# Clearing the edge sums on two engines, fourteen weight loads on another queue, and a reordered start of the node stage

## The diff under test

Four things are changed. `zT` is cleared in five memsets instead of one: two by GpSimd, two by VectorE ahead of its first statistics, and one by VectorE after the weights are scaled. The fourteen later weight loads are issued by SyncE, behind its own loads and ahead of the stores of y, instead of by ScalarE. VectorE normalizes the first five node tiles ahead of the second statistics. The square root of the sizes is taken after tile 22 in place of tile 24, and TensorE's small matmuls between the node and edge stages come in another order.

```diff
@@ sync
             sp.dma_start(ea_sb[:], ea).then_inc(S["edges_in"], 16)
+            sp.wait_ge(S["fc1_zero"], 1)
+            for to, of in ((fc1_sb[0:8, :], fc1[0:8, 0:MUL]), (fc2_sb[:], fc2), (wys[:, :, 1, :], w_s), (wqkv[:], w_qkv), (gpre[:], g_pre),
+                           (wz[:], w_z), (memkt[:], mem_kt), (memk[:], mem_k), (memv[:, 0:HD], mem_v), (wout[:], w_out),
+                           (bout_b[:], b_out.partition_broadcast(P)), (gout_b[:], g_out.partition_broadcast(P)),
+                           (gatew[:], gate_w), (gateb_b[:], gate_b.partition_broadcast(P))):
+                sp.dma_start(to, of).then_inc(S["later_in"], 16)
@@ gpsimd
-            nc.gpsimd.memset(zT[:, 0:4], 0.0).then_inc(S["zeroed"], 1)
-
-            pool.wait_ge(S["zeroed"], 1)
+            nc.gpsimd.memset(zT[:, 0:2], 0.0).then_inc(S["zeroed"], 1)
+            nc.gpsimd.memset(zT[:, 2, 0:1500], 0.0).then_inc(S["zeroed"], 1)
+
+            pool.wait_ge(S["zeroed"], 5)
@@ scalar
-            act.wait_ge(S["fc1_zero"], 1)
-            for to, of in (... the same fourteen ...):
-                act.dma_start(to, of).then_inc(S["later_in"], 16)
...
-            act.wait_ge(S["size_ready"], 1)
-            A.activation(n_norm, n_size, ACT.Sqrt, scale=float(D)).then_inc(S["norm_ready"], 1)
+                if t == NT - 3:
+                    act.wait_ge(S["size_ready"], 1)
+                    A.activation(n_norm, n_size, ACT.Sqrt, scale=float(D)).then_inc(S["norm_ready"], 1)
@@ vector
             V.memset(zeros[:], 0.0).then_inc(S["zeros_ready"], 1)
+            V.memset(zT[:, 2, 1500:NZ], 0.0).then_inc(S["zeroed"], 1)
+            V.memset(zT[:, 3, 0:1000], 0.0).then_inc(S["zeroed"], 1)
...
-            for g in range(NODE_TURNS):
+            normalized(0)
+            statistics(1)
+            for g in range(1, NODE_TURNS):
                 if g + 1 < NODE_TURNS:
                     statistics(g + 1)
                 normalized(g)
...
+            V.memset(zT[:, 3, 1000:NZ], 0.0).then_inc(S["zeroed"], 1)
             dve.wait_ge(S["edges_in"], 48)
...
-            dve.wait_ge(S["zeroed"], 1)
+            dve.wait_ge(S["zeroed"], 5)
@@ tensor
-            pe.wait_ge(S["consts_in"], 16)
-            ... first_ps matmul, wait for later_in, gsum_ps matmuls (moved below)
...
+            pe.wait_ge(S["later_in"], 16 * 14)
+            hidden(0)
+            pe.wait_ge(S["consts_in"], 16)
+            pe.wait_ge(S["first_row"], 1)
+            ... first_ps matmul, gsum_ps matmuls
+            pe.wait_ge(S["scaled"], 1)
+            pe.wait_ge(S["y_sb"], NT)
+            weights(0)
             pe.wait_ge(S["strays_sum"], 1)
             T.matmul(ps[0:1, 6, 0:1], flag_f[:, 0:1], ones[:, 0:1], start=True, stop=True).then_inc(S["flag_ps"], 1)
-            hidden(0)
-            pe.wait_ge(S["scaled"], 1)
+            q_input_transposes(0)
             pe.wait_ge(S["flag_ready"], 1)
-            weights(0)
-            q_input_transposes(0)
```

More of the change, by code:

```diff
@@ L1284, in node_slot @@
                     attention(p - OM_SLOT)
+            pe.wait_ge(S["later_in"], 16 * 14)
+            hidden(0)
+            pe.wait_ge(S["consts_in"], 16)
+            pe.wait_ge(S["first_row"], 1)
+            T.matmul(ps[:, 7, 0:EG], ones[0:1, :], first_f, start=True, stop=True).then_inc(S["first_ps"], 1)
+            for k in range(2):
+                last = T.matmul(ps[:, 5, 0:E], ones, gatew[:, k, :], start=(k == 0), stop=(k == 1))
+            last.then_inc(S["gsum_ps"], 1)
+            pe.wait_ge(S["scaled"], 1)
+            pe.wait_ge(S["y_sb"], NT)
+            weights(0)
             pe.wait_ge(S["strays_sum"], 1)
             T.matmul(ps[0:1, 6, 0:1], flag_f[:, 0:1], ones[:, 0:1], start=True, stop=True).then_inc(S["flag_ps"], 1)
-            hidden(0)
-            pe.wait_ge(S["scaled"], 1)
+            q_input_transposes(0)
             pe.wait_ge(S["flag_ready"], 1)
-            weights(0)
-            q_input_transposes(0)
             flag = pe.value_load(flag_i[0:1, 0:1], min_val=0, max_val=ET * P)
```

## What the kernel has to compute

```python
xn = _layernorm(x, axis=-1)
# graph convolution: y = lin1(xn) * a, gathered by edge source, weighted, summed by edge target
h = silu(edge_scalars @ fc_w1 / sqrt(NES)) * SILU_NORM
w = h @ fc_w2 / sqrt(FCN)
mids = products(w, y[edge_src], edge_attr)
agg = segment_sum(mids, edge_dst)
x = x + gnn(xn, agg) + linear_attention(xn)
# experts: argmax of a gate, capacity C, two matmuls with relu
x = x + ffn(_layernorm(x, axis=-1))
```

## The kernel as it stood

| | |
|---|---|
| median of 3 runs | 900.79 us (900.33 to 901.37) |
| the profiled execution's own time | 902.87 us |
| its span | 900.9 us |
| TensorE busy | 828.1 us (92%) |
| VectorE busy | 609.1 us (68%) |
| GpSimd busy | 507.4 us (56%) |
| ScalarE busy | 263.7 us (29%) |
| mean granted TensorE clock | 0.962 of full |

### Profiler output for the unedited kernel

The page is one execution under the profiler, slowest core; times in us unless marked ns, Lnnn a source line. Parts: engine busy times, 40 slices in busy tenths (PEclk is TensorE's granted clock), DMA queues, the critical chain, the costliest instruction groups (busy, mean ns, idle before and its releaser), DMA issues. The chain is left out here.

```text
span 900.9 us, 25340 instructions
## 1 busy us (share of the span) xinstructions
PE 828.1 (92%) x9783; PEld 585.6 (65%) x9783; DVE 609.1 (68%) x1711; ACT 263.7 (29%) x637; POOL 507.4 (56%) x510
## 2 busy tenths in 40 slices
PE   5799999999999878999999999889979999999994
PEld 5566677666676656776656566679537766677663
DVE  8787788878888888887788788665205434554334
ACT  3633233322333144322333332064211122111220
POOL 4277777777777777777777777304523321332311
PEclk9899999999999999999999999995979999999997
DMA  9435564333333333333333333334322433434200
GB/s 309 143 108 157 163 163 132 104 109 108 109 105 110 111 106 108 106 109 109 108 107 108 106 111 107 103 140 155 133 93 71 153 133 105 146 95 142 73 13 9
DMA packets 51155, 105.45 MB, mean 117 GB/s; under 512 B 12721, under 2 KB 32716, under 8 KB 48994
## 3 DMA queue, kind: packets, MB, share of 16 engines
q0 software_dynamic: 24240, 63.37, 24.5%
q1 hardware_dynamic: 24642, 39.20, 13.2%
q10 hardware_dynamic: 2160, 1.35, 0.5%
HBM read 88.48 MB, written 17.90 MB: 118 GB/s over the span
## 5 line engine op out<-in xcount | busy, mean ns | idle before, releaser
L398 POOL DMA_INDIRECT w_sb<-y_dram,idx_sb x416 | 406.6, 977 | 153.8 <-issue 124.0
L768 DVE TENSOR_TENSOR region<-ps,w_sb 128x384 f32<-128x384 f32 x416 | 210.8, 549 | 0.0
L1200 PE MATMUL ps<-work,region 128*64 128x24 f32 x2496 | 201.1, 216 | 0.0
L1202 PE MATMUL ps<-work,region 128*64 128x24 f32 x2496 | 198.6, 212 | 0.0
L1202 PEld LDWEIGHTS ps<-work,region 128*64 128x64 f32 x2496 | 180.4, 138 | 0.0
L1200 PEld LDWEIGHTS ps<-work,region 128*64 128x64 f32 x2496 | 179.3, 138 | 0.0
L1197 PE MATMUL ps<-work,region 128*64 128x24 f32 x832 | 117.5, 220 | 36.3 <-DVE region L768 34.9
L764 DVE TENSOR_TENSOR region<-ps,w_sb 128x256 f32<-128x256 f32 x208 | 87.6, 421 | 80.1 <-DMA w_sb<-y_dram,idx_sb 76.8
L1198 PE MATMUL ps<-work,region 128*64 128x72 f32 x832 | 135.9, 245 | 0.0
L1197 PEld LDWEIGHTS ps<-work,region 128*64 128x64 f32 x832 | 81.2, 137 | 82.2 <-DVE region L768 61.5
L1174 PE MATMUL ps<-fc_sb,h_sb 64*128 64x256 f32 x832 | 123.0, 416 | 0.6 <-ACT h_sb L512 0.6
(11 more groups left out here) (190 smaller groups left out, 1085.0 us busy)
## 6 DMA issues: line engine op xcount, KB each, us to landing
w_sb<-in_w SPq DMA_DIRECT2D x8, 1024.0 KB, 4.7
zT<-in_w SPq DMA_DIRECT2D x8, 1024.0 KB, 4.9
w_sb<-y_dram,idx_sb POOLq DMA_INDIRECT x416
resid<-in_x SPq DMA_DIRECT2D x5, 640.0 KB, 9.6
y_dram<-region SPq DMA_DIRECT2D x25, 128.0 KB, 2.1
out<-resid SPq DMA_DIRECT2D x5, 640.0 KB, 4.0
buf_dram<-zeros SPq DMA_DIRECT2D x8, 387.0 KB, 3.6
zT<-buf_dram SPq DMA_DIRECT2D x8, 387.0 KB, 5.2
```

Of the source, the lines that this page charges most:

```text
L398: pool.indirect_dma_start(xg[:, k, j, :], None, y_dram[:], bass.IndirectOffsetOnAxis(ap=idx_sb[:, g, j:j + 1], axis=0)).then_inc(rows_in[k ...
L768: last = V.tensor_tensor(prod[:, b, j, 128:512].rearrange("p (c a u) -> p c a u", c=3, a=2), bc(w[:, j, 128:256].rearrange("p (a u) -> p a ...
L1200: T.matmul(bank[0:64, c - 1], prod[:, b, j, c * P:c * P + 64], m[:, 0], start=False, stop=(j == GT - 1 and c == 3), skip_group_check=True)
L1202: last = T.matmul(bank[64:128, 3], prod[:, b, j, c * P + 64:(c + 1) * P], m[:, c], start=False, stop=(j == GT - 1 and c == 3), skip_group_ ...
```

## Expected

The prediction took GpSimd's back-to-back gathers to pace the kernel, so time follows the first gather; the removed stall of about 4 us, less about 0.3 us of waiting, takes 3.7 us off 900.8: 897.1 us, range 895.4 to 899.2.

## Measured

New time over old: 0.9954, so close to no change.

The changed kernel takes 897.09 us (median of 8 runs, 894.41 to 899.51), the kernel before on the same occasions 900.58 us (8 runs). The ratio is 0.9954, 95% interval 0.9938 to 0.9970: 4.1 us less, between 2.7 and 5.6. The profiled execution took 898.15 us, its span 896.4 us (902.87 and 900.9 before).

A forecast was written before the change was run, and what follows sets the result against it.

The forecast's parts named there:

- Main cause: Node stage start: VectorE's 128x5 operation (4.06 us) seems held by GpSimd's memset; ending that near 7.5 us removes about 4 us.
- The gathers carry the time: Edge stage: 416 GpSimd gathers of 977 ns run back to back, so the time follows the first, at 38.97 us.
- VectorE's third memset: Between node and edge stages: this 2 us memset lies beside the gathers, which run up to four groups ahead.
- Only the stall counts from tile 5 on: Node stage: tile 5 still needs two more statistics, so gains the removed stall less about 0.3 us; ScalarE keeps 0.84 us per tile.
- Normalizing first starts TensorE some 6 us sooner: Node stage start: normalizing ahead of the second statistics starts TensorE some 6 us sooner, but only for five tiles.
- The feared slower case: SyncE's fourteen issues delay y's last store by 6.6 us; first gather 2.9 us later, 903.7 us; slower by over 0.2%: 0.05.
- The size: Whole kernel: first gather about 3.7 us earlier, near 35.3 us, and the same 3.7 us off the time.

## Review

### Why the prediction was right, and where a step missed

The prediction was 897.1 us, in a range of 895.4 to 899.2; measured were 897.09 us.

**Main cause.** VectorE's operation on 128x5 elements, which ends the first statistics, had been held until GpSimd's 10.90 us memset was over: it took 4.06 us and ended at 11.67, the memset at 11.65. With part of the clearing given to VectorE, GpSimd is done at 7.53 and the operation takes 0.17 us. The split clearing alone, put into the kernel before, took 896.01 us where the kernel before took 900.17 (ratio 0.9959), as much as the whole change (0.9954). A memset lengthened to end at 14.35 held the operation for 6.95 us, until 14.38, and the kernel took 903.31 us. The Trainium skill, page "SBUF — State Buffer", section "Who interferes with whom", says that a VectorE tensor_scalar, copy or cast in a two-port mode and a GpSimd instruction exclude each other for a whole instruction, and that VectorE operations outside those modes, with at most one input from SBUF (the on-chip memory), are free of it. These traces agree with both: the 128x5 tensor_scalar waited, while VectorE's memset of 1000 columns took 0.89 us and its five statistics 1.73 us beside GpSimd's memset.

**The gathers carry the time.** The step said that 416 gathers run back to back, so that the time follows the first one. Right: the first moved by 3.46 us (38.97 to 35.51), the end of the last by 3.54 us, and over all kernels run the first gather and the time go broadly together:

| kernel | first gather, us | ratio to before |
|---|---|---|
| before | 38.97 | 1 |
| changed | 35.51 | 0.9954 |
| split clearing alone | 35.41 | 0.9959 |
| changed, but zT cleared in one memset | 41.80 | 1.0028 |
| changed, but loads on ScalarE | 38.05 | 0.9994 |
| before, with a longer memset | 42.32 | 1.0045 |
| changed, second square root moved back | 35.97 | 0.9966 |
| the same, with 4 warm-up matmuls | 35.49 | 0.9968 |

The last two ran on a second chip, and their intervals (0.9947 to 0.9987) overlap that of the changed kernel, so their times do not tell them apart from it. VectorE's third memset was forecast to lie beside the gathers. It ran from 29.54 to 31.47, ahead of the first one, behind VectorE's last normalization and before the end of the last tile's scaling (32.90), so it held nothing up.

**Only the stall counts from tile 5 on: right for VectorE, but not for ScalarE.** The step said that tile 5, the first of VectorE's second turn of five tiles, needs two more statistics ahead of its normalization in either order, so that it gains the stall less 0.3 us, and that ScalarE's pace of 0.84 us a tile stays. VectorE's part was right: 18.41 became 14.62, 3.79 us. But ScalarE in the changed kernel did not wait for it. In the kernel before, ScalarE copied tiles 5, 10 and 15 each 0.94 us after VectorE had begun to normalize that turn of five, so VectorE's turns of 4.16 us set the pace. In the changed kernel that distance was 1.61, 1.50 and 1.19 us: ScalarE ran behind VectorE, at its own 0.79 us a tile between tiles 5 and 15. So its gain was 2.78 us at the first copy, 3.12 at tile 5, 3.54 at tile 15 and 3.47 at the last tile. Two limits met here within 0.1 us, TensorE's warm-up ahead of the first copy and VectorE's turns behind the shortened stall. With the square root moved back and the warm-up cut to 4 matmuls, the first copy came a further 2.9 us sooner; ScalarE then waited for VectorE again (0.94 to 0.95 us at tiles 5, 10 and 15), copied tile 15 at 24.06 instead of 24.12, and the first gather did not move (35.49). The prediction had only the second of these limits, and that the first cost no more than 0.3 us was luck.

**"Normalizing first starts TensorE some 6 us sooner": this step missed.** VectorE's first normalization did come 6.10 us sooner, but TensorE's first transposes only 2.73 us (14.72 to 11.99) and ScalarE's first copy 2.78 us. I had looked at the producer and at none of the consumers' own queues. TensorE was in its own warm-up (matmuls at the start whose results nobody uses) until about 12.0, and ScalarE had the square root of the second five tiles in its program ahead of the first copy; that one had to wait for the second statistics, now behind the normalization. The warm-up was the limit: the first copy came 0.49 us after the first transposes here (11.99, 12.48), and 0.48 us after them with the square root moved out of its way (11.26, 11.74). It did little harm to the sum, since ScalarE had caught up with VectorE's turns almost fully by tile 15. So the early normalization brought nothing: the kernel with the split alone starts ScalarE's copies at 12.26 and the gathers at 35.41, the changed one at 12.48 and 35.51. Without the moved loads it even costs: with the fourteen loads back on ScalarE, that engine loads its table until 10.38, the second statistics end late, and the first gather comes at 38.05 (ratio 0.9994).

**The stores behind the fourteen loads.** The feared slower case, in which all of SyncE's issue time falls on the last store, did not come. SyncE was through the loads at 16.77 (estimated 18), and the last store led to the first gather 2.61 us after ScalarE's last tile, against 2.60 before.

**The size.** The first gather was forecast at 35.3 and came at 35.51. The 0.2 us are what ScalarE lost against VectorE: tile 5 was normalized 3.79 us sooner, the last tile scaled 3.47. The time was forecast as 3.7 us less; the medians of the same runs differ by 3.5, and the ratio gives 4.1 (2.7 to 5.6), so the runs do not tell 3.5 from 3.7.

### What to carry to other kernels

A very small VectorE operation with a long duration is not a costly operation: look for a GpSimd instruction that ends with it, and shorten that, or give part of its work to VectorE's idle time. When a producer is moved forward, follow each consumer's own queue up to the moved piece, for what it has placed ahead and for what it waits; then find the first piece that the new order does not help, here tile 5, since the gain cannot grow past that piece's own. Where a back-to-back stage follows, its first instruction can tell more than the span of a single execution: the profiled execution with the longer memset had a shorter span than the kernel before (900.0 against 900.9 us), although its first gather came 3.35 us later and its median was 3.1 us longer.

### What the runs showed of the hardware

TensorE's clock made late starts costlier than their delay. With the clearing in one memset under the new order, TensorE was busy for 0.82 us between 12 and 16 us, had the 1.2 GHz level from 16 to 20 us (granted clock 0.50), and the first gather came 2.83 us later than in the kernel before, although ScalarE's first copy was only 1.09 us later (16.35 against 15.26). TensorE waited 3.29 us for that copy. With the loads on ScalarE, after a warm-up that ran until 11.8, it was busy for 0.79 us in the same stretch and waited 3.21 us, and kept 1.00. The Trainium skill, page "TensorE: Matmul & The Clock Gate", section "What's actually happening", says that an idle TensorE falls to 1.2 GHz; the first of these two agrees, and the second shows that a nearly equal gap need not do it.

The length of the gather stage differs between executions of an unchanged stage: from the first gather's start to the last one's end it was 530.77 us with the split alone, 533.06 in the kernel before and 532.98 in the changed one. These 2.3 us are more than half of the change's gain; for comparison, runs of the changed kernel spread from 894.41 to 899.51 us. What makes the difference was not tried.
